# Keys and queries of a six-layer block from split fp32r operands, with the queries turned by VectorE

**Trace summary.** One profiled execution on the slowest core, in us unless ns is written; L12 is line 12 of the kernel. 1 busy time (PEld: TensorE's weight loads), 2 busy tenths in 40 slices (PEclk: granted clock), 3 DMA queues, 4 the chain that ended last, 5 costly groups with the idle time before them and its releaser, 6 DMA issues.

```text
span 588.1 us, 12233 instructions
## 1 busy us (share of the span) xinstructions
PE 574.6 (98%) x4157; PEld 512.2 (87%) x4157; DVE 488.7 (83%) x831; ACT 434.7 (74%) x764; POOL 326.8 (56%) x396
## 2 busy tenths in 40 slices
PE   7999999999999999999999999999999999999997
PEld 7899888888978989889889898898898898888887
DVE  4887898979878888889889888888898788788675
ACT  2679595875876877868868768768778687687762
POOL 6897145656853863441451542433524767877663
PEclk9999999999999999999999999999999999999999
DMA  8409242323323344445444435445452442432202
GB/s 268 120 12 327 75 161 82 128 91 124 130 86 118 104 130 144 120 132 164 124 136 156 128 127 164 110 154 151 113 164 68 120 148 83 126 130 62 79 37 108
DMA packets 75374, 73.57 MB, mean 125 GB/s; under 512 B 27312, under 2 KB 65584, under 8 KB 75312
## 3 DMA queue, kind: packets, MB, share of 16 engines
q1 hardware_dynamic: 72688, 68.51, 37.1%
q0 software_dynamic: 2048, 4.20, 2.4%
q10 hardware_dynamic: 576, 0.09, 0.1%
HBM read 40.26 MB, written 32.51 MB: 124 GB/s over the span
## 4 chain that ended last, share of the span: by engine, by line
PE 75%; POOL 8%; issue 5%; DVE 4%; DMA 3%; ACT 3%; SPq 1%; another core or an unknown queue 0%; ACTq 0%; DVEq 0%; POOLq 0%
PE psY L538 24%; PE psH L432 6%; PE psT L580 6%; PE psH L433 6%; PE psH L434 6%; PE psS L612 6%; PE psM L592 6%; PE psT L427 5%; PE psT L646 5%; PE psS L481 2%; POOL gate L2130 1%; POOL qsm L2176 1%; DMA turned<-through 1%; POOL gate L2111 1%; POOL rstd L2079 1%
## 5 line engine op out<-in xcount | busy, mean ns | idle before, releaser
L538 PE MATMUL psY<-w_all,hid 128*128 128x128 f32 x1504 | 183.4, 275 | 1.5 <-DVE hid L1599 0.8
L538 PEld LDWEIGHTS psY<-w_all,hid 128*128 128x128 f32 x1504 | 177.0, 192 | 4.9 <-issue 2.3
L1599 DVE TENSOR_TENSOR hid<-psH,hsl 128x512 f32<-128x512 f32 x191 | 126.9, 678 | 17.5 <-ACT hsl L990 16.3
L990 ACT ACTIVATE hsl<-psH 128x512 f32<-128x512 f32 x191 | 108.1, 591 | 36.4 <-PE psH L434 32.7
L2176 POOL TENSOR_TENSOR qsm<-qe,qrec 128x1024 f32<-128x1024 f32 x24 | 46.5, 1938 | 107.9 <-DVE qrec L1675 107.9
L2154 POOL TENSOR_TENSOR xn_lo<-xn,xn_hi 128x512 fp32r<-128x512 f32 x48 | 60.7, 1285 | 66.7 <-ACT xn_hi L1062 65.2
L432 PE MATMUL psH<-xn_hi,w_hi 128*128 128x512 f32 x191 | 85.7, 449 | 1.0 <-DVE hid L1599 1.0
L1028 ACT ACTIVATE xh<-X,shift,rstd 128x128 f32<-128x128 f32 x188 | 77.0, 483 | 7.5 <-POOL shift L2083 7.2
L433 PE MATMUL psH<-xn_hi,w_lo 128*128 128x512 f32 x191 | 75.6, 396 | 0.0
L434 PE MATMUL psH<-xn_lo,w_hi 128*128 128x512 f32 x191 | 75.3, 394 | 0.0
L2079 POOL TENSOR_TENSOR rstd<-veps,minus_half 128x8 f32<-128x8 f32 x44 | 73.3, 1666 | 0.0
(11 more groups left out here) (163 smaller groups left out, 997.5 us busy)
## 6 DMA issues: line engine op xcount, KB each, us to landing
through<-turn SPq DMA_DIRECT2D x22, 512.0 KB
turn<-through SPq DMA_DIRECT2D x88, 128.0 KB
through<-blocks SPq DMA_DIRECT2D x20, 512.0 KB
turned<-through SPq DMA_DIRECT2D x80, 128.0 KB
wb<-expert_rows SPq DMA_DIRECT2D x40, 128.0 KB, 2.0
sorted_x<-blocks SPq DMA_DIRECT2D x5, 512.0 KB, 5.5
xs_xsT<-sorted_x SPq DMA_DIRECT2D x40, 64.0 KB, 2.4
sorted_y<-ys SPq DMA_DIRECT2D x10, 256.0 KB, 2.4
```

The costliest lines, as they stand in the source:

```text
L538: last = nc.tensor.matmul(tile(psY, t), tile(hid[:, c, :], t), w2_all[:, n // NBATCH, c, :], start=(c == 0 and t == 0), stop=(c == NC - 1) ...
L990: nc.scalar.activation(hsl[:, i % 2, :], psH[:, i % 2, :], ACT.Copy, scale=SLOPE) \
L1599: nc.vector.tensor_tensor(hid[:, i % NC, :], psH[:, i % 2, :], hsl[:, i % 2, :], ALU.max) \
```

**Old kernel.**

| what | value |
|---|---|
| time, median of 3 runs | 590.46 us (589.13 to 591.93) |
| span of the profiled execution | 588.1 us |
| TensorE (PE) busy | 574.6 us, 98% |
| VectorE (DVE) busy | 488.7 us, 83% |
| ScalarE (ACT) busy | 434.7 us, 74% |
| GpSimd (POOL) busy | 326.8 us, 56% |
| chain that ended last | PE 75%, POOL 8%, issue 5%, DVE 4%, DMA 3%, ACT 3% |

**Task.**

```python
for i in range(6):
    xn = layernorm(x, ln1_w[i], ln1_b[i])
    q = heads(xn @ wq[i])                      # 8 heads of 16 features
    k = heads(xn @ wk[i])
    v = heads(xn @ wv[i])
    q = softmax(q, axis=-1)                    # over the 16 features of a head
    k = softmax(k, axis=-2)                    # over the tokens
    context = einsum('bhnd,bhne->bhde', k, v)
    x = merge(einsum('bhnd,bhde->bhne', q, context)) @ wo[i] + bo[i] + x
    xn = layernorm(x, ln2_w[i], ln2_b[i])
    hdn = xn @ w1[i]
    x = where(hdn >= 0, hdn, 0.01 * hdn) @ w2[i] + x
return x_in + x * silu(top1_expert(layernorm(x_in)))
```

**Change tried.** For items 4 to 23, keys and queries are both feature-major, each from `hi_w x hi_x`, `lo_w x hi_x` and `hi_w x lo_x` in fp32r over 512 columns. ScalarE writes the input to `expk` and its high part to `xnT_hi`; GpSimd writes the low part. VectorE turns the queries from `psM` into `qe` in 32x32 blocks, where every head's 16 features lie side by side; GpSimd subtracts the maxima in place; after exponential, sums and scaling VectorE turns `qe` back to `qsmT`. The eight TensorE transposes and ScalarE's copy to `qsmT` are left out for these items. The weights are split once per layer. All five orders are new; a few functions take items of layer 0 as before. `feature_major1` and `feature_major2` are cut into a put and a take. For items from 4 on, attention writes `psM` instead of `psT`.

```diff
+            def halves_times_high(dst, n, which):
+                hi_w, lo_w = kq_hi[:, n // NBATCH % 2, which, :], kq_lo[:, n // NBATCH % 2, which, :]
+                for h in (slice(0, HALF), slice(HALF, T)):
+                    nc.tensor.matmul(dst[:, h], hi_w, xnT_hi[:, h], start=True, stop=False)
+                    nc.tensor.matmul(dst[:, h], lo_w, xnT_hi[:, h], start=False, stop=False)
+            def halves_times_low(dst, n, which):
+                hi_w = kq_hi[:, n // NBATCH % 2, which, :]
+                for h in (slice(0, HALF), slice(HALF, T)):
+                    last = nc.tensor.matmul(dst[:, h], hi_w, xnT_lo[:, h], start=False, stop=True)
+                return last
...
             def queries(n):
+                    if in_layer0(n):
...
+                    else:
+                        if n == NBATCH:
+                            pe.wait_ge(sig("qe_ready"), NBATCH)
+                        else:
+                            pe.wait_ge(sig("x1_added"), n)
+                        pe.wait_ge(sig("kq_staged"), n // NBATCH)
+                        pe.wait_ge(sig("xnT_hi_ready"), after_layer0(n) + 1)
+                        halves_times_high(psM, n, 1)
+                        return
+            def queries_low(n):
+                    pe.wait_ge(sig("xnT_lo_ready"), after_layer0(n) + 1)
+                    halves_times_low(psM, n, 1).then_inc(sig("q_done"), 1)
             def queries_by_feature(n):
-                if there(n):
+                if there(n) and in_layer0(n):
...
# ScalarE, attention_input(n), items from 4 on
-                        nc.scalar.activation(natural(xnT[:, :]), by_tile(turned1[:, :]), ACT.Identity,
+                        act.wait_ge(sig("tk_done"), n)
+                        nc.scalar.activation(natural(expk[:, :]), by_tile(turned1[:, :]), ACT.Identity,
                                              bias=param(1, n), scale=param(0, n)).then_inc(sig("xnT_ready"), 1)
+                        act.wait_ge(sig("xnT_ready"), n + 1)
+                        nc.scalar.activation(xnT_hi[:, :], expk[:, :], ACT.Copy).then_inc(sig("xnT_hi_ready"), 1)
# VectorE
+            def turn_queries(n):
+                if there(n) and not in_layer0(n):
+                    dve.wait_ge(sig("q_done"), n + 1)
+                    dve.wait_ge(sig("qsmT_ready"), n)
+                    nc.vector.transpose(qe[:, :], psM[:, :]).then_inc(sig("q_turned"), 1)
+            def queries_by_feature(n):
+                if there(n) and not in_layer0(n):
+                    dve.wait_ge(sig("qsm_ready"), n + 1)
+                    dve.wait_ge(sig("attn_done"), n)
+                    nc.vector.transpose(qsmT[:, :], qe[:, :]).then_inc(sig("qsmT_ready"), 1)
# GpSimd
+            def lower_queries(n):
+                if there(n) and not in_layer0(n):
+                    pool.wait_ge(sig("qmax_ready"), n + 1)
+                    nc.gpsimd.tensor_tensor(by_head(qe[:, :]), by_head(qe[:, :]), over_head(qmax[:, :]),
+                                            ALU.subtract).then_inc(sig("q_lowered"), 1)
+            def low_xnT(n):
+                if there(n) and not in_layer0(n):
+                    pool.wait_ge(sig("xnT_hi_ready"), after_layer0(n) + 1)
+                    nc.gpsimd.tensor_tensor(xnT_lo[:, :], expk[:, :], xnT_hi[:, :].bitcast(F32), ALU.subtract) \
+                        .then_inc(sig("xnT_lo_ready"), 1)
# TensorE, one slot of the steady state: the part around the change
             def slot(s):
-                attention(s - 2)
-                output(s - 4, 4)
...
-                keys(s - 1)
-                queries(s - 1)
...
-                queries_by_feature(s - 1)
-                hidden(s - 3, 6)
-                hidden(s - 3, 7)
+                output(s - 3, 3)
+                hidden(s - 3, 6)
+                hidden(s - 3, 7)
...
+                attention(s - 1)
...
+                queries(s)
+                keys(s)
+                keys_low(s)
+                queries_low(s)
...
```

More of the change, by code:

```diff
@@ L399, in _ @@
                     .then_inc(sig("ffn_loaded"), 16)
[L400 to L410, removed]
-            def slot(s):
-                groups(s)
-                feature_major2(s - 2)
-                feature_major1(s)
+            put2(1)
+            take2(1)
+            put2(2)
+            take2(2)
+            put1(4)
+            take1(4)
+            put2(3)
+            take2(3)
+            put1(5)
+            take1(5)
+            put2(4)
+            take2(4)
+            put1(6)
+            take1(6)
+            put2(5)
+            take2(5)
+            put1(7)
+            take1(7)
+            put1(8)
+            take1(8)
+            put2(6)
+            take2(6)
+            put2(7)
+            take2(7)
+            put1(9)
+            take1(9)
+            groups(10)
+            put2(8)
+            take2(8)
+            put1(10)
+            def slot(s):
+                take1(s)
+                if s < 23:
+                    groups(s + 1)
+                if s < 23:
+                    put2(s - 1)
+                if s < 23:
+                    take2(s - 1)
+                if s < 23:
+                    put1(s + 1)
             for s in range(10, 24):
                 slot(s)
-            feature_major2(22)
+            put2(22)
+            take2(22)
             store_output()
@@ L591, in queries @@
-                    for t in range(NT):
-                        last = nc.tensor.matmul(tile(psM, t), tile(xnT, t), wq_all[:, n // NBATCH, :],
-                                                start=True, stop=True)
+                    if in_layer0(n):
+                        pe.wait_ge(sig("xnT_ready"), n + 1)
+                        wait(pe, "qe_ready", n)
+                        if n == 3:
+                            pe.wait_ge(sig("place_step"), 2)
+                        for t in range(NT):
+                            last = nc.tensor.matmul(tile(psM, t), tile(xnT, t), wkq_all[:, 0, 1, :],
+                                                    start=True, stop=True)
+                    else:
+                        if n == NBATCH:
+                            pe.wait_ge(sig("qe_ready"), NBATCH)
+                        else:
+                            pe.wait_ge(sig("x1_added"), n)
+                        pe.wait_ge(sig("kq_staged"), n // NBATCH)
+                        pe.wait_ge(sig("xnT_hi_ready"), after_layer0(n) + 1)
+                        halves_times_high(psM, n, 1)
+                        return
@@ L637, in queries_by_feature @@
                         pe.wait_ge(sig("expkT_ready"), n + 1)
[L638 removed]
+                    transposes(attention_bank(n), qe).then_inc(sig("tq_done"), 1)
             def attention(n):
@@ L713, in _ @@
             hidden(0, 3)
+            context(2)
+            output(0, 1)
             ranks()
+            hidden(0, 4)
+            mixing(2)
+            hidden(0, 5)
+            queries_by_feature(2)
+            queries(3)
+            output(0, 2)
+            value_bias(3)
             attention(2)
-            hidden(0, 4)
-            hidden(0, 5)
+            hidden(0, 6)
+            output(0, 3)
             keys(3)
[L719 to L723, removed]
             hidden(0, 7)
@@ L728, in _ @@
             output(0, 7)
-            queries(3)
+            output_bias(3)
             keys_by_token(3)
@@ new lines, in _ @@
+            attention(8)
+            output(6, 4)
+            output(6, 5)
+            hidden(7, 0)
+            output(6, 6)
+            hidden(7, 1)
+            hidden(7, 2)
+            output(6, 7)
+            queries(9)
+            keys(9)
+            keys_low(9)
+            queries_low(9)
+            hidden(7, 3)
+            output(7, 0)
+            keys_by_token(9)
+            hidden(7, 4)
+            key_sums(9)
+            output(7, 1)
+            context(9)
+            output(7, 2)
@@ L895, in slot @@
+            mixing(9)
+            hidden(7, 5)
+            def slot(s):
                 output(s - 3, 3)
-                queries_by_feature(s - 1)
                 hidden(s - 3, 6)
                 hidden(s - 3, 7)
+                if s < 23 and group_of(s + 1) is not None:
+                    apply_expert(group_of(s + 1))
+                if s < 23:
+                    attention(s - 1)
+                if s < 23:
+                    output(s - 3, 4)
+                if s < 23:
+                    output(s - 3, 5)
+                if s < 23:
+                    hidden(s - 2, 0)
+                if s < 23:
+                    output(s - 3, 6)
+                if s < 23:
+                    hidden(s - 2, 1)
+                if s < 23:
+                    hidden(s - 2, 2)
+                if s < 23:
+                    output(s - 3, 7)
+                if s > 10:
+                    queries_by_feature(s - 2)
+                if s < 23:
+                    queries(s)
+                if s < 23:
```

(176 more changed lines are left out.)

851 lines of the change are left out of this document (442 added, 409 removed).

**Effect.** New time over old: 1.0404, so slower.

The changed kernel takes 614.65 us (median of 4 runs, 613.03 to 615.12) where the kernel before takes 589.80 (4 runs, 588.06 to 591.93): a ratio of 1.0404, 95% interval 1.0374 to 1.0434. It is 25 us slower; 571 was predicted. The profiled execution has a span of 611.3 us, against 588.1.

What follows compares the result with a forecast made beforehand. The prediction took TensorE to bound the kernel's middle, with VectorE almost full after the change. From 590.5 us it took 16 for the steady items and 3 for start and end: about 571 us, range 558 to 584.

Steps and rivals of the forecast that it cites:

- TensorE needs 21.4 us an item: Items from 4 on: TensorE's work after the change, with 1.49 us an item taken off, against about 22.9 us before.
- VectorE needs 21.1 us an item: Items from 4 on: VectorE's work rises from 19.9 us by net one operation of 1.24 us.
- I expect 22.0 to 22.2 us an item: Steady state: TensorE and VectorE will not both run full; gain 0.8 us an item, 16 us over 20 items.
- GpSimd has room in the middle and less where it gathers rows: GpSimd gets some 4.5 us an item, with less room where it scatters and gathers; its steps lie in the queries' chain.
- The new orders may win back 2 to 4 us at start and end: Start and end of the kernel: 2 to 4 us of TensorE's 13.5 us idle time there won back.
- The strongest way to the other side: Queries' chain no longer fits its slot, attention late: 23.3 us an item, about 598 us; chance of slower 0.06.

**Why the prediction was wrong.**

The main cause of the 25 us (614.65 against 589.80) is that the time is set by handoffs, not by TensorE's amount of work. In the steady slots the engines' new orders close to a ring of handoffs from one item to the next, of 23.4 us, longer than the old slot of 22.95. TensorE works 16.0 us from the key sums to the last output product; then VectorE adds that output, takes statistics and two maxima and only then the key maxima, ScalarE takes the exponential, TensorE transposes and ScalarE copies, before the next key sums can start. The shortened passes of keys and queries lie beside VectorE's part of this ring. On top of it come the steps that the change adds: GpSimd's low part of the input makes the slot 23.8 us, and the longer chain of the queries costs most where GpSimd also gathers rows. Of the 23.2 us by which the profiled executions differ, 9.2 lie in the steady stretch (items 10 to 18), 12.9 in the gather stage (items 18 to 23), 3.4 ahead of item 10, and the end gives 2.3 back.

Leaving out the third pass of keys and queries and GpSimd's low part took 614.65 to 610.01 us (slot 23.8 to 23.4). Leaving out the two added handoffs of the queries as well, GpSimd's subtraction and VectorE's turn back, took it to 600.70. There the kernel has less work on TensorE than the change promised, none of these added steps, and is still 9.6 us slower than the kernel before (591.08 beside it): the ring is as long as it was, 23.4 us, while TensorE stands waiting for the exponential of the keys 1.1 us an item in it. From item 10 to 18 it takes 190.4 us where the kernel before takes 183.6, and in the gather stage 119.9 where that takes 115.1.

Step by step:

- TensorE needs 21.4 us an item: about right. A slot has 36 fp32r passes at 0.23 us and 116 other instructions at 0.111: 21.2. The kernel before has 24, four instructions of the key product at 0.43 and 140 others: 22.8, close to its slot of 22.95, in which TensorE never stands idle. TensorE did bound the kernel before.
- VectorE needs 21.1 us an item: near, 21.58 busy in a slot of 23.76, 20.85 in one of 23.89. It is not full, but in the ring it works with one wait of 0.30 us: output added, two statistics, two maxima, key maxima, 4.2 us in all (312.11 to 316.33). In the kernel before the key maxima came straight after the keys, and VectorE even waited 1.09 us for them.
- "I expect 22.0 to 22.2 us an item", a gain of 0.8 us in each of 20 items. This is the step that failed. It took the slot from the largest sum of busy time and added 0.6 for friction; the slot is the longest way around the waits, and here it is 23.4 us even with a third of the passes of keys and queries (four of twelve) and GpSimd's low part left out. That cut took 0.92 us an item from TensorE and gave back 0.4, near the 0.3 us that the key maxima had waited for the late low part; TensorE's wait for the exponential grew from 0.5 to 1.1 us an item. On that two-pass kernel, leaving out a quarter of ScalarE's second normalisation gave nothing (610.04 against 610.01), and taking 0.8 us an item from VectorE ahead of the key maxima, inside the ring, gave 9 us (600.93). Over 20 items the step is worth 16 us of predicted gain; between items 10 and 18 alone there are 9.2 us of loss instead.
- GpSimd has room in the middle and less where it gathers rows: named, but given no price in the sum. From item 18 to 23 the kernel after takes 128.0 us instead of 115.1. GpSimd's subtraction from the queries now precedes four gathers and the scaling follows them, then VectorE turns: 10.35 us from the start of the subtraction to attention (514.00 to 524.35). Leaving out the subtraction and the turn back, on top of the two-pass cut, gave back 4.8 us there, 6.7 before item 10 (4.2 against the changed kernel itself) and 0.3 in the middle.
- The new orders may win back 2 to 4 us at start and end: the end is 2.3 us shorter, the way to item 10 is 3.4 longer.
- The strongest way to the other side, that the queries' chain no longer fits its slot (23.3 us an item, 598 us), had the direction. In the start and the gather stage it is part of what happened; in the middle it was the keys' chain, and dearer (23.8 us an item).

How little slack such orders have shows on the kernel before: with one step of 1.94 us added to its queries' chain on GpSimd, busy for 56% of the span, it took 620.05 us in a single execution, instead of 591.08.

The Trainium skill, Perfetto Trace Analysis, Identifying the Most-Contended Engine, says that matmul busy time is not a good measure of how close a kernel is to its limit, as pipelined instructions look smaller, and to use the time of the weight loads, among others, instead; also that the engine with the highest occupancy is to be optimised first. By the first, the traces agree in part: some 30 us of work (an estimate: 1.5 us an item, 20 items) left TensorE, its weight loads' time fell by 18.8 us (512.2 to 493.4) and its busy time by only 10.9 (574.6 to 563.7). By the second, the prediction reasoned so and missed: TensorE was the fullest engine, its work was cut, and the time rose 4%.

What stays open: the ring is read from the traces and borne out by these cuts, but how much of its length is the new orders and how much the new operations is not settled. Other orders with the same operations took 631.28 us, 17 more, about half of it because the transfers that zero the sorted rows came late and VectorE had to wait for the buffer they read; the old orders with the new operations were not tried. The cut in VectorE's part of the ring gave 0.33 us of slot for 0.8 of work: ScalarE's own order then ended last, by 0.26 us. The same kernel with ScalarE trimmed too was 5 us slower (605.70), with 1.3 to 2.0 us more in each of three slots; two of them show longer waits for transfers, whose cause is open. How long another order would make the ring was not measured.

**What to carry to other kernels.**

With fixed orders on several engines, as here, the time of a slot is the longest closed way through the handoffs, not the largest busy sum: before you price work saved on the full engine, find the next engine that it hands to and see whether the saved stretch lies beside a branch as long. Where the full engine has no gap, do not take it that the others' steps have slack, however idle they are, and price each added step by where its result is awaited. In a stage where an engine has other work, price the added step with that work in between. Before moving a transfer, see which buffer it reads and who writes that buffer next.

**What the runs showed that was not expected.**

TensorE's clock. When the late attention of the gather stage starts, the granted clock falls; windows of the kernel after:

```profile
522.00:524.30 2.30, 0.41 (x2) 0.00 (x0) 1.34 (x2) 2.09 (x4) 1.90 (x2) 1.00 0.56 217
524.30:526.30 2.00, 1.95 (x9) 1.98 (x10) 1.63 (x3) 0.96 (x1) 1.91 (x2) 0.52 0.56 168
526.30:528.00 1.70, 1.70 (x11) 1.70 (x10) 0.00 (x0) 0.00 (x0) 1.70 (x2) 0.56 0.70 187
```

TensorE had been busy for 0.41 of 2.30 us, at a clock of 1.00. Then the clock is at 0.52 and 0.56, mostly its lower level, 1.2 of 2.4 GHz, and the 16 instructions of attention take 3.65 us instead of 1.95; a late result is paid for twice, 1.7 us here. The Trainium skill, TensorE: Matmul & The Clock Gate, What's actually happening, has these two levels, with idleness bringing the lower one; the trace agrees. In the kernel with the orders moved TensorE waited 6.84 us for VectorE, and the next 5 us, in which it was busy throughout, ran wholly at 0.50.

VectorE turns 128x1024 fp32 in blocks in 1.24 us whether it reads PSUM (1.239) or SBUF (1.235). GpSimd's subtraction of the same size takes 1.94 us with an fp32 result and 2.40 with an fp32r one.
